# Cross-attention and ternary feed-forward block: query products three batches ahead, softmax maxima turned into rows, second feed-forward product with tokens on partitions

## The chip, the cores and the metric

One core of a Trainium2 chip. The metric is device microseconds of one execution, as the median of the runs.

## The reference, cut

```python
# x (32, 128, 128), context (32, 120, 128), mask (32, 1, 1, 120), 16 heads of 8, F = 512
def attention(query, key, mask):                      # key and value come from context
    Q = (query @ Wq.T + bq)  # -> (B, 16, 128, 8)
    K = (key @ Wk.T + bk)    # -> (B, 16, 120, 8)
    V = (key @ Wv.T + bv)
    scores = jnp.einsum('bhqd,bhkd->bhqk', Q, K) / sqrt(8)
    scores = jnp.where(mask == 0, -jnp.inf, scores)
    attn = jax.nn.softmax(scores, axis=-1)
    return jnp.einsum('bhqk,bhkd->bhqd', attn, V)     # -> (B, 128, 128)

def ternary_linear(x, w):
    alpha = jnp.mean(jnp.abs(w))
    w_t = jnp.sign(w) * (jnp.abs(w) > 0.5 * alpha)
    rms = jnp.sqrt(jnp.mean(x * x, axis=-1, keepdims=True))
    return (x / (rms + 1e-8)) @ w_t.T

def ffn(x, w_up, w_down):
    return ternary_linear(gelu(ternary_linear(x, w_up)), w_down)

x = x + tanh(g_xattn[0]) * attention(layernorm(x), context, mask)
x = x + tanh(g_ffn[0]) * ffn(layernorm(x), w_up, w_down)
```

## The kernel before

Batches are taken one at a time, and loads, layer norm and projections in quads of four batches. The scores are computed twice for each batch: with queries on partitions (`by_query`, for the maximum over keys, which VectorE reduces), and with keys on partitions (`by_key`, into the four banks `ps_k`), where `shift` adds the negated maximum by 16 products against the identity before ScalarE takes the exponential. `products` multiplies by the values, a copy and `turn_back` bring the result to tokens on partitions, and VectorE divides and adds it to `xs`. The maxima of batch t + 1 are taken while batch t is in its exponentials, and the projections of the next quad are spread over the batches, each through the one bank `ps_p`. After the last batch comes the feed-forward part by quads: `up`, Gelu, squares, `down` with features on partitions, a copy of its result (`ffn_t`), `turn_out`, and a scaled add on VectorE. Three of the four chunks of `down` are split into a rounded part (VectorE) and a rest (GpSimd), and multiplied as fp32r; the fourth is multiplied in fp32.

Of the kernel before, what the change touches and what calls it, by code (L numbers as in the profile page):

```python
# [5 lines left out]
F32 = mybir.dt.float32  # L6
# [10 lines left out]
F = 512  # L17
# [6 lines left out]
FS = 3  # L24
# [8 lines left out]
def flamingo_kernel(nc, x, context, mask, g_xattn, g_ffn, wq, bq, wk, bk, wv, bv, w_up, w_down, out):  # L33
# [5 lines left out]
    with ctx:  # L39
# [6 lines left out]
        def sem(name):  # L46
# [23 lines left out]
        masked_row = sb("masked_row", [1, QUADS, NB * KV])  # L70
# [20 lines left out]
        neg_max = sb("neg_max", [S, 2, H], BF16)  # L91
        probs = sb("probs", [KV, R, R, S])
# [22 lines left out]
        wd_t = sb("wd_t", [128, FC, D], F32R)  # L115
        y = sb("y", [S, NB, D])
        y_hi = sb("y_hi", [128, NB * S], F32R)
        y_lo = sb("y_lo", [128, NB * S], F32R)
# [3 lines left out]
        h_hi, h_lo = ([k[:, n * FS * NB * S:(n + 1) * FS * NB * S].rearrange("p (c t) -> p c t", c=FS)  # L122
                       for k in (k_rows[0][:], k_rows[1][:])] for n in range(2))
        ffn_t = sb("ffn_t", [D, NB * S])
        square_sum = sb("square_sum", [128, 2, NB * S])
        pair_sum = sb("pair_sum", [128, 2, NB * S])
# [13 lines left out]
        down_bank = ps_q[:, 0:512]  # L140
        back_bank = ps_q[:, 512:1024]
# [3 lines left out]
        ld_w = sem("ld_w")  # L145
# [15 lines left out]
        pad_ok = sem("pad_ok")  # L161
# [28 lines left out]
        qdiag_ok = [sem(f"qdiag_ok{p}") for p in range(2)]  # L190
        kdiag_ok = [sem(f"kdiag_ok{p}") for p in range(2)]
        s_ps = sem("s_ps")
        max_ok = sem("max_ok")
        st_ps = sem("st_ps")
# [24 lines left out]
        hhi_ok = sem("hhi_ok")  # L219
        hlo_ok = sem("hlo_ok")  # L220
        ft_ok = sem("ft_ok")
        back_ps = sem("back_ps")
# [16 lines left out]
        GELU0, SUM0, MEANSQ0, FT0, RES0 = FC, 1, 1, 1, 1  # L239
# [3 lines left out]
        task_at = {(0, 0): KP, (0, 1): XT, (1, 0): QP, (2, 0): VP, (3, 0): CT}  # L243
        first_bank_of = {CT: k_bank[0], KP: k_bank[1], VP: k_bank[2], XT: ps_p[:], QP: k_bank[3]}
        first_tasks = (CT, KP, VP, XT, QP)
# [16 lines left out]
        def quads_deep(eng, step):  # L262
            with eng.Fori(0, QUADS // 2 - 2) as it:
                for par in range(2):
                    step(it, par, 3)
            for last in range(4):
                step(QUADS // 2 - 2 + last // 2, last % 2, 3 - last)

        @block.sync
        def _(sp):  # L270
            def load_x(q, par):
                sp.dma_start(xs[:, bass.ds(q * NB + 1, NB), :], x[bass.ds(q * NB, NB)].rearrange("b s d -> s b d")) \
                    .then_inc(ld_x[par], 16)
# [5 lines left out]
            load_x(0, 0)  # L279
            load_context(0, 0)  # L280
            for n, g in enumerate((g_xattn, g_ffn)):
                sp.dma_start(gates[:, n:n + 1], g.rearrange("(o n) -> o n", o=1).to_broadcast([128, 1])) \
                    .then_inc(ld_gates, 16)
            for n, b in enumerate((bq, bk)):
                sp.dma_start(qk_bias_raw[:, n:n + 1], b.rearrange("(p o) -> p o", o=1)).then_inc(ld_qk_bias, 16)
            sp.dma_start(mask_rows[:], mask).then_inc(ld_masks, 16)
            sp.dma_start(mask_all[:], mask.rearrange("(q n) k -> q (n k)", n=NB)).then_inc(ld_mask_all, 16)
            load_context(1, 1)
            load_x(1, 1)
            sp.dma_start(v_bias[:], bv.rearrange("(o n) -> o n", o=1).to_broadcast([128, D])).then_inc(ld_v_bias, 16)  # L290

            def spread_k(q, par):
                sp.wait_ge(k_ok, q + 1)
                for u in range(PAIRS):
                    for n in range(R):
                        sp.dma_start(k_pairs[par][2 * n::2 * R, u, n, :].bitcast(F32),  # L296
                                     k_all[par][64 * u + n:64 * u + 64:R, :]).then_inc(kdiag_ok[par], 16)

            def spread_mask(q, par):
                for s in range(2):  # L300
                    sp.dma_start(k_pairs[par][64 * s + 1:64 * s + 2].bitcast(F32).rearrange("p u n c -> p (u n) c"),
                                 masked_row[:, bass.ds(q, 1), :].to_broadcast([1, PAIRS * R, NB * KV])) \
# [740 lines left out]
```

## Time and profile before

| | |
|---|---|
| Time, median of 3 | 293.51 us (292.42 to 294.56) |
| Profiled execution: its own time, span | 293.84 us, 292.0 us |
| Granted TensorE clock, mean | 0.965 |
| PE busy, weight loads | 242.0 us (83%), 149.1 us (51%) |
| DVE, ACT, POOL busy | 195.0 us (67%), 156.4 us (54%), 94.9 us (33%) |
| Chain that ended last | PE 49%, DVE 14%, ACT 13%, issue 9%, POOL 8%, SPq 4% |
| First exponential (`probs`) starts | 28.04 us |
| Last copy of an attention result (`att_t`) starts | 219.48 us |

PE is TensorE's matmuls, PEld its weight loads, DVE is VectorE, ACT ScalarE, POOL GpSimd, SPq the queue of SyncE that issues DMAs. The 32 batches lie between the last two rows, the beginning ahead of them, the feed-forward part behind them.

### The profile page before, as it was taken

Reading aid. Unit: us, or ns where it says so; the run is one execution under the profiler, and the core shown is the slowest. Engines: PE = TensorE matmul, PEld = TensorE weight load, DVE = VectorE, ACT = ScalarE, POOL = GpSimd, SP = SyncE. Lnnn points to the kernel's source line nnn. Section 1 sums busy time; section 2 is a strip of 40 time slices with the busy share of each in tenths; the row PEclk is TensorE's granted clock in tenths of the full one; section 3 lists DMA queues with packets and bytes.
Section 4 is the critical chain, followed back from the end, with each engine's and each line's share of the span. In section 5 each row is a group of like instructions: output and inputs, shape, how many; then the busy total and the mean of one; then the engine's idle time right before and its main releaser. Section 6 shows DMA issues by size and latency. Waiting matters only on the chain.

```text
span 292.0 us, 6762 instructions
## 1 busy us (share of the span) xinstructions
PE 242.0 (83%) x2448; PEld 149.1 (51%) x2448; DVE 195.0 (67%) x484; ACT 156.4 (54%) x230; POOL 94.9 (33%) x88
## 2 busy tenths in 40 slices
PE   3865988889997998898999899889885978787964
PEld 2553445446554455444644555545454755565742
DVE  7404456755756646675585665776867999999973
ACT  7331355544565464654556446454567756676730
POOL 6781001101100110110110011470205877777771
PEclk9997799999999999999999999999998699999995
DMA  5225032014005003202301200300000001111112
GB/s 126 60 74 173 19 85 81 2 47 136 2 34 142 4 21 88 70 6 71 103 0 36 74 0 25 88 2 0 2 2 0 0 2 36 36 36 36 36 38 72
DMA packets 19464, 13.62 MB, mean 47 GB/s; under 512 B 3048, under 2 KB 17272, under 8 KB 19448
## 3 DMA queue, kind: packets, MB, share of 16 engines
q1 hardware_dynamic: 19016, 13.21, 16.5%
q10 hardware_dynamic: 432, 0.20, 0.3%
q8 instruction: 10, 0.16, 0.2%
q14 instruction: 6, 0.05, 0.1%
HBM read 4.88 MB, written 2.10 MB: 24 GB/s over the span
## 4 chain that ended last, share of the span: by engine, by line
PE 49%; DVE 14%; ACT 13%; issue 9%; POOL 8%; SPq 4%; DMA 2%; DVEq 1%; ACTq 0%; POOLq 0%
PE ps_k L604 12%; PE ps_k L610 11%; ACT probs L501 11%; PE ps_o L619 6%; PE ps_q L596 5%; DVE pair_sum L969 4%; POOL rms L429 3%; PE ps_p L583 3%; PE ps_p L588 3%; PE ps_p L580 3%; PE ps_o L626 2%; DVE neg_max L800 2%; POOL k_rows L419 2%; DVE xs L1011 2%; SPq L296 2%
## 5 line engine op out<-in xcount | busy, mean ns | idle before, releaser
L800 DVE TENSOR_REDUCE neg_max<-ps_q 128x8 bf16<-128x960 f32 x64 | 73.8, 1153 | 28.4 <-PE ps_q L596 28.3
L501 ACT ACTIVATE probs<-ps_k,exp_bias_quad 120x1024 f32<-120x1024 f32 x64 | 70.7, 1112 | 15.3 <-PE ps_k L610 15.3
L604 PE MATMUL ps_k<-q_diag,k_all 32*120 32x512 f32 x256 | 36.3, 636 | 14.1 <-ACT probs L501 14.1
L619 PEld LDWEIGHTS ps_o<-probs,v_blocks 120*32 120x32 f32 x1024 | 24.3, 109 | 40.0 <-issue 35.8
L619 PE MATMUL ps_o<-probs,v_blocks 120*32 120x128 f32 x1024 | 41.4, 279 | 2.1 <-DVE att L812 1.4
L809 DVE RECIPROCAL inv_den<-ps_o 128x16 f32<-128x16 f32 x33 | 8.5, 258 | 50.6 <-PE ps_o L626 50.6
L519 ACT ACTIVATE att_t<-ps_o 128x256 f32<-128x256 f32 x32 | 12.3, 384 | 55.7 <-PE ps_o L619 55.7
L361 POOL TENSOR_TENSOR rstd<-var_eps,minus_half 128x4 f32<-128x4 f32 x8 | 8.2, 1020 | 101.4 <-DVE var_eps L791 101.2
L419 POOL TENSOR_TENSOR k_rows<-act_h,k_rows 128x512 fp32r<-128x512 f32 x24 | 33.9, 1440 | 16.5 <-DVE k_rows L964 16.5
L610 PE MATMUL ps_k<-ident_b,neg_max 128*120 128x128 bf16 x512 | 36.4, 225 | 0.3 <-DVE neg_max L800 0.3
L596 PE MATMUL ps_q<-k_rows,q_pairs 64*128 64x480 f32 x128 | 31.5, 488 | 5.9 <-DMA q_diag<-q_all 3.4
L610 PEld LDWEIGHTS ps_k<-ident_b,neg_max 128*120 128x120 bf16 x512 | 31.7, 135 | 6.9 <-issue 6.4
L365 POOL TENSOR_TENSOR xs<-xs,gated_bias 128x512 f32 (+1 forms) x8 | 10.2, 1273 | 39.5 <-DVE xn L795 39.4
L527 ACT ACTIVATE act_h<-ps_k 128x512 f32<-128x512 f32 x32 | 16.8, 602 | 10.9 <-PE ps_k L726 10.9
L596 PEld LDWEIGHTS ps_q<-k_rows,q_pairs 64*128 64x128 f32 x128 | 12.1, 186 | 19.1 <-issue 11.9
L604 PEld LDWEIGHTS ps_k<-q_diag,k_all 32*120 32x120 f32 x256 | 9.6, 176 | 22.9 <-ACT probs L501 21.7
L969 DVE TENSOR_TENSOR pair_sum<-squares 128x512 f32<-128x512 f32 x16 | 21.2, 1362 | 0.0
L725 PE MATMUL ps_k<-y_hi,wu_t 128*128 128x512 f32 x32 | 14.3, 446 | 4.2 <-DVE y_lo L912 3.4
L533 ACT ACTIVATE squares<-act_h 128x512 f32<-128x512 f32 x32 | 17.5, 627 | 0.0
L429 POOL TENSOR_TENSOR rms<-mean_sq,half 128x4 f32<-128x4 f32 x8 | 12.1, 1513 | 10.5 <-DVE mean_sq L990 10.5
L745 PE MATMUL ps_q<-k_rows,wd_t 128*128 128x512 f32 x24 | 13.8, 577 | 0.0
L726 PE MATMUL ps_k<-y_lo,wu_t 128*128 128x512 f32 x32 | 13.5, 421 | 0.0
(135 smaller groups left out, 365.1 us busy)
## 6 DMA issues: line engine op xcount, KB each, us to landing
xs<-in_x SPq DMA_DIRECT2D x8, 256.0 KB, 3.6
q_pairs<-q_all SPq DMA_DIRECT2D x16, 128.0 KB, 2.3
q_diag<-q_all SPq DMA_DIRECT2D x32, 64.0 KB, 1.9
context_in<-in_ctx SPq DMA_DIRECT2D x8, 240.0 KB, 4.1
k_rows<-k_all SPq DMA_DIRECT2D x64, 30.0 KB
out<-xs SPq DMA_DIRECT2D x7, 256.0 KB, 2.3
k_rows<-masked_row SPq DMA_DIRECT2D x16, 15.0 KB
wu_raw<-in_L_ffn_w_up SPq DMA_DIRECT2D x1, 256.0 KB, 3.2
```

The lines of the kernel that those rows point to most:

```text
L419: pool.tensor_tensor(h_lo[par][:, c, :], act_h[par][:, c, :], h_hi[par][:, c, :].bitcast(F32), ALU.subtract).then_inc(hlo_ok, 1)
L429: pool.tensor_tensor(rms[:], mean_sq[:], half[:, 0:NB], ALU.pow).then_inc(rms_ok, 1)
L501: act.activation(probs[:, 2 * u:2 * u + 2].rearrange("p r n s -> p (r n s)"), ps_k[0:KV, u * 1024:(u + 1) * 1024], ACT.Exp, bias=exp_bias_ ...
L527: act.activation(act_h[par][:, c, :], k_bank[c], ACT.Gelu).then_inc(gelu_ok, 1)
L533: act.activation(squares[:, c, :], act_h[par][:, c, :], ACT.Square).then_inc(sq_ok, 1)
L596: mm = pe.matmul(ps_q[:, s * 512:s * 512 + R * KV], q_pairs[par][rows, u, b * S:(b + 1) * S], k_pairs[par][rows, u, :, b * KV:(b + 1) * KV ...
L604: pe.matmul(k_bank[r][0:KV], k_all[par][rows, b * KV:(b + 1) * KV], q_diag[par][rows, :, b * S:(b + 1) * S], start=True, stop=False)
L610: mm = pe.matmul(k_bank[r][0:KV, n * S:(n + 1) * S], neg_max[:, b % 2, R * r + n:R * r + n + 1].to_broadcast([S, KV]), ident_b[:], start=F ...
L619: mm = pe.matmul(ps_o[32 * j:32 * j + 32, u * S:(u + 1) * S], v_blocks[par][:, b, h, :], probs[:, h // R, h % R, :], start=(a == 0), stop= ...
L725: pe.matmul(k_bank[c], w, y_hi[:], start=True, stop=False)
L800: dve.tensor_reduce(neg_max[:, b % 2, 8 * u:8 * u + 8].rearrange("p (r n) -> p r n", r=2), ps_q[:].rearrange("p (r c) -> p r c", r=2)[:, : ...
L969: dve.tensor_tensor(pair_sum[:, n, :], squares[:, 2 * n, :], squares[:, 2 * n + 1, :], ALU.add) \
```

## The change

- `by_query` and its maxima run three batches ahead of the exponentials (one before), and projections two quads ahead. `probs` and `y_hi`, `y_lo` have two buffers.
- The maxima of a batch are turned once into rows (`turn_maxima`, 4 small products, and a copy on ScalarE, `max_rows`). `shift` takes 16 products from four rows each, one row group for each bank, against the selector `row_of`; it is issued for all four banks, and both exponentials wait for the whole of it.
- `by_key` and `shift` of batch t + 1 are issued straight after the exponentials of batch t, ahead of the value products of batch t.
- The second feed-forward product has tokens on partitions: the activations are the stationary operand, 128 x 128, in fp32, the weights move, and tanh of the gate is multiplied into the weights. The rounded and rest parts, the copy `ffn_t` and `turn_out` are gone.
- The beginning is rewritten: weights by one semaphore each, the order of the first projections, the clearing of buffers shared out differently over the engines, the scatter of queries and keys issued on two queues with keys first, and the first batch's second `by_query` in two of the `ps_k` banks. Two of the first evacuations go to VectorE.

```diff
```

## Rows read from the trace of the kernel before

**Rows 1.** Busy time of each engine from 120 to 150 us; timeline of PE and ACT.

```profile
core 0: us, PE busy (x) PEld busy (x) DVE busy (x) ACT busy (x) POOL busy (x), PEclk, DMA share, GB/s
120.00:150.00 30.00, 27.09 (x350) 15.59 (x348) 18.57 (x46) 16.11 (x21) 3.44 (x4) 1.00 0.17 44
...
126.07 1.10 PE L610 MATMUL ps_k<-ident_b,neg_max 128*120 128x128 bf16 x16
...
130.57 1.13 PE L604 MATMUL ps_k<-q_diag,k_all 32*120 32x512 f32 x8 [0.18 <-ACT probs L501]
...
132.21 0.96 PEld L610 LDWEIGHTS ps_k<-ident_b,neg_max 128*120 128x120 bf16 x16 [0.20 <-issue]
```

**Rows 2.** Timeline of the beginning.

```profile
24.47 0.48 PE L596 MATMUL ps_q<-k_rows,q_pairs 64*128 64x480 f32 x2 [3.36 <-DMA q_diag<-q_all]
```

**Rows 3.** Timeline: a wait early in the feed-forward part; one value projection.

```profile
225.07 0.79 PE L725 MATMUL ps_k<-y_hi,wu_t 128*128 128x512 f32 x1 [3.44 <-DVE y_lo L912]
...
140.10 1.13 PE L588 MATMUL ps_p<-w_t,context_t 128*120 128x128 f32 x8
```

More of the change, by code:

```diff
@@ L160, in flamingo_kernel @@
         vones_ok = sem("vones_ok")
-        pad_ok = sem("pad_ok")
+        pad_ok = [sem(f"pad_ok{p}") for p in range(2)]
         tanh_ok = sem("tanh_ok")
@@ L292, in spread_k @@
[L292 to L302, printed above, removed]
-                        .then_inc(kdiag_ok[par], 16)
@@ L646, in _ @@
+            pe.wait_ge(max_ok, 2)
+            turn_maxima(0).then_inc(maxt_ps, 1)
+            diag_of_quad(0, 1)
             by_key(0, 0)
-            pe.wait_ge(max_ok, 1)
-            by_query(0, 0, 1)
+            pe.wait_ge(rowof_ok, 1)
+            pe.wait_ge(maxrows_ok, 1)
+            shift()
+            pe.wait_ge(max_ok, 3)
+            by_query(1, 0, 1)
+            pe.wait_ge(q_ok, 2)
+            prepare(VP, 1, 0, 1, ps_p[:])
+            pe.wait_ge(ones_ok, 1)
+            for n in range(2):
+                pe.matmul(ps_o[:, n * S:(n + 1) * S], ones[:], ones[:], start=True, stop=True)
@@ L650, in turn_y, with turn_weights @@
+            pe.wait_ge(max_ok, 4)
+            turn_maxima(1).then_inc(o_ps, O0)
+            by_query(2, 0, 0)
+            pe.wait_ge(max_ok, 5)
+            by_query(2, 0, 1)
+            def turn_weights(n):
+                pe.wait_ge(tern_ok, n + 1)
+                for c in range(FC):
+                    mm = pe.transpose(ps_p[:, c * 128:(c + 1) * 128], tern[:, n, c * 128:(c + 1) * 128], ident[:])
+                mm.then_inc(ternt_ps, 1)
             def turn_y(q):
@@ new lines, in step @@
+                    more = [ahead or b + n < NB for n in range(4)]
+                    pe.wait_ge(exp_ok, EXP0 + PAIRS * (t + 1))
+                    if more[1]:
+                        if b == 3:
+                            diag_of_quad(pars[1], k + par + 1)
+                        by_key((b + 1) % NB, pars[1])
+                        pe.wait_ge(maxrows_ok, t + 2)
+                        shift()
+                    if more[2]:
+                        pe.wait_ge(max_ok, PAIRS * (t + 3))
@@ new lines, in step @@
+                    if more[3] and b in early_query:
+                        if b == 1:
+                            first_of_quad(pars[3], k + par + 1)
+                        by_query((b + 3) % NB, pars[3], 0)
+                    if ahead == 1 and b == 0:
+                        pe.wait_ge(o_ok, t + 1)
+                        pe.wait_ge(abs_ok, 2)
+                        pe.matmul(abs_total, ones[:], abs_sum[:], start=True, stop=True).then_inc(abs_ps, 1)
+                    turn_back(t)
@@ L701, in step @@
+                    if ahead == 0 and b == 2:
+                        pe.wait_ge(ylo_ok, 1)
+                        turn_y(1)
+                    if more[3] and b not in early_query:
+                        if b == 1:
+                            first_of_quad(pars[3], k + par + 1)
+                        by_query((b + 3) % NB, pars[3], 0)
                     pe.wait_ge(att_ok, t + 1)
```

778 lines of the change are left out of this document (431 added, 347 removed).

## The prediction

> In the attention loop TensorE is the limit: it is busy 27.09 of 30 us at full clock, and a batch takes about 6 us (192 us for 32), although VectorE and ScalarE are busy only some 60% and 54% of it [rows 1]. What is left of its idle time are waits within the batch: `by_key` waits for the second exponential, the first products wait for the division. The change orders the work so that TensorE always has something ready. By itself it saves little of TensorE's work: `shift` costs 1.10 us a batch, and in four row groups I expect some 0.65 us, as the row-grouped `by_key` shows overlap; turning the maxima gives 0.2 us back. The new ring, exponentials 2.2 us, ScalarE's evacuation and two copies 1.2 us beside `by_key` 1.13 us [rows 1], then `shift` and handovers about 0.9 us, is some 4.5 us and stays below TensorE's own 5.1 to 5.2 us. With leftover waits I put a batch at 5.4 us: 0.6 us x 32 = 19 us less.
>
> The beginning: the first `by_query` starts at 24.47 us, released by the scatter of queries, which comes behind all keys [rows 2]. Earlier keys and two queues should bring the first exponential forward by 6 us.
>
> The feed-forward part: early on TensorE waits 3.44 us for the one `y_lo` buffer, at a reduced clock; the second buffer removes about 4 us. In the steady part the splitting on VectorE and GpSimd goes, which also slow one another, but the fp32 product costs four value projections, 4 x 1.13 = 4.5 us a quad less overlap [rows 3], for 3.2 plus 0.65 us of `down` and `turn_out`. TensorE then binds at 7.2 us instead of 7.7 us: 3 us over six quads.
>
> Sum: 293.5 - 19 - 6 - 4 - 3 = 261.5 us; I say 263 for a lower clock somewhere.
>
> The strongest way to the other side: the fused `shift`, which holds back both exponentials, and the extra copy on ScalarE put that ring on the critical path at 6.2 us a batch, and fp32 `down` lengthens a quad by 1.5 us; against the gains at the beginning that ends at 302 us.
>
> Predicted 263 us, range 253 to 276; faster by over 1%: 0.93, within 1%: 0.03, slower: 0.04.

## The result and the profile after

The kernel after takes 241.74 us (239.93 to 243.71), against 293.24 us before in the same comparison: ratio 0.822, 95% interval 0.816 to 0.828. That is 51.5 us less, faster than the lower end of the range given (253 us).

| | before | after |
|---|---|---|
| Profiled execution, span | 292.0 us | 238.1 us |
| PE busy | 242.0 us (83%) | 215.1 us (90%) |
| DVE, ACT, POOL busy | 195.0, 156.4, 94.9 us | 179.4, 151.2, 54.3 us |
| Granted TensorE clock, mean | 0.965 | 0.983 |
| Beginning: up to the first exponential | 28.0 us | 22.2 us |
| Loop: from there to the last copy of an attention result (`att_t`) | 191.5 us | 156.1 us |
| Feed-forward part: the rest | 72.5 us | 59.8 us |

The three stretches give 5.8, 35.4 and 12.7 us, 53.9 us of span in all: the two profiled executions took 293.8 and 239.9 us.

Busy times in the loop and in the steady feed-forward part of the kernel after (span of the window, then each engine's busy time, granted clock, DMA share, GB/s); the first answers to the window row in [rows 1], 27.09 of 30 us at a period of about 6 us:

```profile
120.00:150.00 30.00, 28.36 (x460) 17.56 (x452) 23.06 (x46) 20.23 (x33) 1.59 (x3) 1.00 0.13 41
...
190.00:225.00 35.00, 35.00 (x271) 32.95 (x270) 26.02 (x71) 24.95 (x48) 6.02 (x10) 1.00 0.14 40
```

TensorE has no idle time left in the second, and little in the first. In the steady part of the loop a group of four batches takes 24.10 us before and 18.58 us after (`by_key` of one batch and of the fourth after it start at 118.83 and 142.93 us before, at 66.31 and 84.89 us after), so a batch takes 6.02 and 4.64 us. The same columns from 60 to 150 us, before:

```profile
60.00:150.00 90.00, 81.00 (x1004) 46.31 (x1004) 55.96 (x141) 48.48 (x63) 8.29 (x10) 1.00 0.21 58
```

and after:

```profile
60.00:150.00 90.00, 86.84 (x1383) 53.22 (x1378) 72.00 (x166) 62.96 (x101) 8.83 (x12) 1.00 0.19 56
```

Of the 6.02 us TensorE is busy for 5.42 us and idle for 0.60 us; of the 4.64 us it is busy for 4.48 us and idle for 0.16 us. Most of the gain is work that TensorE no longer does.

The chain of work that ended last shows what a batch consisted of. Before (start, duration, what; two batches start at 119.96 and 125.56):

```profile
119.96 0.57 PE ps_o L619 x16
120.53 1.03 PE ps_k L610 x16
121.57 0.22 PE ps_o L626 x2
...
122.20 0.57 PE ps_p L576 x4
...
122.94 0.33 issue
123.27 1.12 ACT probs L501
124.39 0.04 issue
124.43 1.13 PE ps_k L604 x8
125.56 0.57 PE ps_o L619 x16
```

And after (one batch):

```profile
103.47 1.06 PE ps_k L667 x8
104.54 0.23 PE ps_k L680 x16
104.76 0.41 PE ps_o L695 x2
105.17 0.44 PE ps_p L634 x4
105.61 0.41 PE ps_q L659 x2
106.02 1.01 PE ps_o L688 x32
107.03 0.06 PE ps_o L673 x4
```

Three things differ. The shift (`L610` before, `L680` after) holds TensorE for 0.23 us instead of 1.03 us, plus 0.06 us for the turning of the maxima (`L673`). The value products are one group of 32 instructions (`L688`, 1.01 us) instead of two groups of 16 (`L619`, 0.57 us each). And before, the chain leaves TensorE: a projection (`L576`), its evacuation between the two exponentials, then the second exponential, 122.78 to 124.43, 1.65 us. TensorE was not idle in all of that: beside it ran 16 instructions of the value products (from 122.69 us) and a `by_query` (from 123.53 us), and it waited 0.19 and 0.41 us, 0.60 us in all. After, the chain of this batch holds nothing but TensorE, and from 30 to 170 us ScalarE has no part of it; VectorE has, 7 us of the 110 up to 140 us and 17 of the last 30, 8 of these the maxima (`neg_max`). The exponentials of the kernel after start at 104.81, 109.39, 113.91 and, twelve batches after the first, at 160.51: 4.64 us a batch.

This is the core of the diff:

```diff
...
-        neg_max = sb("neg_max", [S, 2, H], BF16)
-        probs = sb("probs", [KV, R, R, S])
+
+
+        neg_max = [sb(f"neg_max{p}", [S, R, 32], BF16) for p in range(2)]
+        max_rows = sb("max_rows", [128, S], BF16)
+        row_of = sb("row_of", [128, R, KV], BF16)
+        row_sum = sb("row_sum", [128, R])
+        probs = [sb(f"probs{p}", [KV, R, R, S]) for p in range(2)]
         att_t = sb("att_t", [128, 2, S])
...
-        y_hi = sb("y_hi", [128, NB * S], F32R)
-        y_lo = sb("y_lo", [128, NB * S], F32R)
+        y_hi = [sb(f"y_hi{p}", [128, NB * S], F32R) for p in range(2)]
+        y_lo = [sb(f"y_lo{p}", [128, NB * S], F32R) for p in range(2)]
         act_h = [sb(f"act_h{p}", [128, FC, NB * S]) for p in range(2)]
         squares = sb("squares", [128, FC, NB * S])
-
-        h_hi, h_lo = ([k[:, n * FS * NB * S:(n + 1) * FS * NB * S].rearrange("p (c t) -> p c t", c=FS)
-                       for k in (k_rows[0][:], k_rows[1][:])] for n in range(2))
-        ffn_t = sb("ffn_t", [D, NB * S])
         square_sum = sb("square_sum", [128, 2, NB * S])
-        pair_sum = sb("pair_sum", [128, 2, NB * S])
+        pair_sum = tern_neg
...
-        task_at = {(0, 0): KP, (0, 1): XT, (1, 0): QP, (2, 0): VP, (3, 0): CT}
-        first_bank_of = {CT: k_bank[0], KP: k_bank[1], VP: k_bank[2], XT: ps_p[:], QP: k_bank[3]}
-        first_tasks = (CT, KP, VP, XT, QP)
+        before_products = {0: XT, 1: QP, 2: KP}
+        after_products = {0: CT, 3: VP}
+
+
+        early_query = (1, 2)
+        first_tasks = ((CT, 0, ps_p[:]), (KP, 0, k_bank[1]), (XT, 0, k_bank[0]), (QP, 0, k_bank[3]),
+                       (VP, 0, k_bank[2]), (CT, 1, k_bank[0]), (XT, 1, k_bank[1]), (KP, 1, ps_p[:]))
+
+        by_vector = ((CT, 1), (XT, 1))
+
+        spare_pair = ps_k[:, 2 * 512:4 * 512]
...
-            def low_parts(q, par):
-                for c in range(FS):
-                    pool.wait_ge(hhi_ok, FS * q + c + 1)
-                    pool.tensor_tensor(h_lo[par][:, c, :], act_h[par][:, c, :], h_hi[par][:, c, :].bitcast(F32),
-                                       ALU.subtract).then_inc(hlo_ok, 1)
...
+            def out_of_bank(t):
+
+                act.wait_ge(o_ps, O0 + t)
+                act.activation(att_t[:].rearrange("p a s -> p (a s)"), ps_o[:, 0:2 * S], ACT.Copy).then_inc(o_ok, 1)
+
+            def maxima_to_rows():
+                act.activation(max_rows[:], turned_max, ACT.Copy).then_inc(maxrows_ok, 1)
+
+            act.wait_ge(maxt_ps, 1)
+            maxima_to_rows()
             def step(k, par, ahead):
                 q = 2 * k + par
...
                     t = NB * q + b
                     if b == 0:
                         act.wait_ge(bquad_ok, q + 1)
+                    act.wait_ge(st_ps, t + 1)
+
+                    late = (b - 1) % NB
+                    more = ahead >= (2 if b else 1)
                     for u in range(PAIRS):
-                        act.wait_ge(st_ps, PAIRS * t + u + 1)
-                        act.activation(probs[:, 2 * u:2 * u + 2].rearrange("p r n s -> p (r n s)"),
+                        act.activation(probs[b % 2][:, 2 * u:2 * u + 2].rearrange("p r n s -> p (r n s)"),
                                        ps_k[0:KV, u * 1024:(u + 1) * 1024], ACT.Exp,
                                        bias=exp_bias_quad[par][:, b:b + 1], scale=SCALE).then_inc(exp_ok, 1)
-                        task = task_at.get((b, u))
-                        if task == CT:
-                            if ahead == 2:
-                                evacuate(task, q + 2, par, ps_p[:])
-                        elif task and ahead:
-                            evacuate(task, q + 1, 1 - par, ps_p[:])
...
+                        if u == 0 and more and late == 0:
+                            evacuate(XT, q + 2, par, ps_p[:])
+                    if more and late == 1:
+                        act.wait_ge(diag_ok[1 - par], 16 * R * (k + par + 1))
+                        evacuate(QP, q + 2, par, ps_p[:])
+                    if more and late == 2:
+                        evacuate(KP, q + 2, par, ps_p[:])
...
-                    act.wait_ge(o_ps, t + 1)
-                    act.activation(att_t[:].rearrange("p a s -> p (a s)"), ps_o[:, 0:2 * S], ACT.Copy) \
-                        .then_inc(o_ok, 1)
+                    out_of_bank(t)
+                    if ahead or b < 3:
+                        maxima_to_rows()
+                    if more and late == 0:
+                        evacuate(CT, q + 2, par, ps_p[:])
+                    if more and late == 3:
+                        evacuate(VP, q + 1, 1 - par, ps_p[:])
...
-                act.wait_ge(down_ps, q + 1)
-                act.activation(ffn_t[:], down_bank, ACT.Copy, scale=tanh_g[:, 1:2]).then_inc(ft_ok, 1)
             quads(act, stage)
...
-            def shift(b, u):
-                for r in (2 * u, 2 * u + 1):
-                    for n in range(R):
-                        mm = pe.matmul(k_bank[r][0:KV, n * S:(n + 1) * S],
-                                       neg_max[:, b % 2, R * r + n:R * r + n + 1].to_broadcast([S, KV]),
-                                       ident_b[:], start=False, stop=(n == R - 1))
+            def turn_maxima(b):
+
+                for r in range(R):
+                    mm = pe.matmul(turned_max[32 * r:32 * r + 32], neg_max[b % 2][:, r, :], ident_b[:], start=True, stop=True)
+                return mm
+
+            def shift():
+                for n in range(R):
+                    for r in range(R):
+                        rows = slice(32 * r, 32 * r + R)
+                        mm = pe.matmul(k_bank[r][0:KV, n * S:(n + 1) * S], row_of[rows, n, :], max_rows[rows, :],
+                                       start=False, stop=(n == R - 1))
                 mm.then_inc(st_ps, 1)
...
                 for b in range(NB):
                     t = NB * q + b
-                    more = b < 3 or ahead
-                    nb, npar = (b + 1, par) if b < 3 else (0, 1 - par)
+                    pars = [(par + (b + n) // NB) % 2 for n in range(4)]
+                    more = [ahead or b + n < NB for n in range(4)]
+                    pe.wait_ge(exp_ok, EXP0 + PAIRS * (t + 1))
+                    if more[1]:
+                        if b == 3:
+                            diag_of_quad(pars[1], k + par + 1)
+                        by_key((b + 1) % NB, pars[1])
+                        pe.wait_ge(maxrows_ok, t + 2)
+                        shift()
+                    if more[2]:
+                        pe.wait_ge(max_ok, PAIRS * (t + 3))
+                    if more[3] and b in early_query:
+                        if b == 1:
+                            first_of_quad(pars[3], k + par + 1)
+                        by_query((b + 3) % NB, pars[3], 0)
...
+                    turn_back(t)
+                    if b in before_products and ahead >= 2:
+                        next_task(before_products[b], q + 2, k + 1, par)
...
-                    for u in range(PAIRS):
-                        pe.wait_ge(max_ok, PAIRS * t + u + 1)
-                        shift(b, u)
-                    turn_back(t)
-                    if more:
-                        if b == 3:
-                            pe.wait_ge(kdiag_ok[npar], 16 * (PAIRS * R + 2) * (k + par + 1))
-                            pe.wait_ge(qdiag_ok[npar], 16 * (R + PAIRS) * (k + par + 1))
-                        by_query(nb, npar, 0)
-                    next_task(task_at.get((b, 0)), k, par, ahead)
+                        pe.wait_ge(ternt_ok, 1)
+                        turn_weights(1)
...
+                    if more[3] and b not in early_query:
+                        if b == 1:
+                            first_of_quad(pars[3], k + par + 1)
+                        by_query((b + 3) % NB, pars[3], 0)
                     pe.wait_ge(att_ok, t + 1)
                     if b == 0:
                         pe.wait_ge(v_ok, q + 1)
-                    products(b, par, 0)
-                    if more:
-                        pe.wait_ge(max_ok, PAIRS * t + 3)
-                        by_query(nb, npar, 1)
-                    next_task(task_at.get((b, 1)), k, par, ahead)
...
-                    pe.wait_ge(exp_ok, EXP0 + PAIRS * t + 2)
-                    if more:
-                        by_key(nb, npar)
-                    products(b, par, 1).then_inc(o_ps, 1)
+                    for u in range(PAIRS):
+                        mm = products(b, par, u)
+                    if more[2]:
+                        mm = turn_maxima(b + 2)
+                    mm.then_inc(o_ps, 1)
+                    if b in after_products and ahead >= 2:
+                        next_task(after_products[b], q + 2, k + 1, par)
+                    if more[3]:
+                        if b == 1:
+                            rest_of_quad(pars[3], k + par + 1)
+                        pe.wait_ge(max_ok, PAIRS * (t + 3) + 1)
+                        by_query((b + 3) % NB, pars[3], 1)
             quads(pe, step)
...
-            def up(q):
+            def up(q, par):
                 pe.wait_ge(yhi_ok, q + 1)
                 pe.wait_ge(ylo_ok, q + 1)
                 for c in range(FC):
                     w = wu_t[:, c * 128:(c + 1) * 128]
                     pe.wait_ge(gelu_ok, FC * q + c + 1)
-                    pe.matmul(k_bank[c], w, y_hi[:], start=True, stop=False)
-                    pe.matmul(k_bank[c], w, y_lo[:], start=False, stop=True).then_inc(up_ps, 1)
-
-            def sum_squares(b, par):
-                return pe.matmul(ps_o[:, b:b + 1], square_sum[:, par, b * S:(b + 1) * S],
-                                 ones[:, 0:1], start=True, stop=True)
-
-            def down(q, par, last=False):
-                pe.wait_ge(ft_ok, FT0 + q)
-                for c in range(FS, FC):
-                    pe.wait_ge(gelu_ok, GELU0 + FC * q + c + 1)
-                    pe.matmul(down_bank, wd_t[:, c, :].bitcast(F32), act_h[par][:, c, :], start=(c == FS), stop=False)
+                    pe.matmul(k_bank[c], w, y_hi[par][:], start=True, stop=False)
+                    pe.matmul(k_bank[c], w, y_lo[par][:], start=False, stop=True).then_inc(up_ps, 1)
+
+            def sum_squares(q, par):
                 pe.wait_ge(sqsum_ok, SUM0 + q + 1)
                 pe.wait_ge(meansq_ok, MEANSQ0 + q)
-                if last:
-                    for b in range(NB):
-                        mm = sum_squares(b, par)
-                    mm.then_inc(ssq_ps, 1)
-                for c in range(FS):
-                    pe.wait_ge(hhi_ok, FS * q + c + 1)
-                    pe.matmul(down_bank, wd_t[:, c, :], h_hi[par][:, c, :], start=False, stop=False)
-                    pe.wait_ge(hlo_ok, FS * q + c + 1)
-                    mm = pe.matmul(down_bank, wd_t[:, c, :], h_lo[par][:, c, :], start=False, stop=(c == FS - 1))
-                    if c < FS - 1 and not last:
-                        sum_squares(c, par)
+                for b in range(NB):
+                    mm = pe.matmul(ps_o[:, b:b + 1], square_sum[:, par, b * S:(b + 1) * S], ones[:, 0:1],
+                                   start=True, stop=True)
+                mm.then_inc(ssq_ps, 1)
+
+            def down(q, par, n):
+
+                pe.wait_ge(gelu_ok, GELU0 + FC * (q + 1))
+                pe.wait_ge(res_ok, RES0 + NB * (q - 1) + 2 * (n + 1))
+                for b in (2 * n, 2 * n + 1):
+                    for c in range(FC):
+                        mm = pe.matmul(ps_q[:, n * 512 + (b % 2) * D:n * 512 + (b % 2 + 1) * D],
+                                       act_h[par][:, c, b * S:(b + 1) * S], wd_t[:, c, :],
+                                       start=(c == 0), stop=(c == FC - 1))
                 mm.then_inc(down_ps, 1)
-                if not last:
-                    for b in range(FS - 1, NB):
-                        mm = sum_squares(b, par)
-                    mm.then_inc(ssq_ps, 1)
-
-            def turn_out(q):
-                pe.wait_ge(ft_ok, FT0 + q + 1)
-                pe.wait_ge(res_ok, RES0 + NB * q)
-                for b in range(NB):
-                    mm = pe.transpose(back_bank[:, b * D:(b + 1) * D], ffn_t[:, b * S:(b + 1) * S], ident[:])
-                mm.then_inc(back_ps, 1)
-
-            up(0)
+
+            up(0, 0)
             turn_back(B)
-            turn_y(1)
             pe.wait_ge(att_ok, B + 1)
             def stage(k, par, ahead):
                 q = 2 * k + par
                 if ahead:
-                    up(q + 1)
+                    up(q + 1, 1 - par)
                 if ahead == 2:
                     turn_y(q + 2)
-                down(q, par, last=(ahead == 0))
-                turn_out(q)
+                down(q, par, 0)
+                sum_squares(q, par)
+                down(q, par, 1)
             quads(pe, stage)
...
-                    more = b < 3 or ahead
+                    if ahead == 1 and b == 0:
+
+                        dve.wait_ge(t_ps, t + 1)
+                        thresholds()
                     finish(t)
-                    if more:
-                        maximum(t + 1, b + 1, 0)
                     if b == 1:
                         dve.wait_ge(xb_ok, q + 1)
-                    if ahead == 2 and b == 2:
-                        dve.wait_ge(stats_ok, NB * (q + 3))
-                    residual(t)
-                    if more:
-                        maximum(t + 1, b + 1, 1)
+                    if b not in early_query:
+                        residual(t)
+                    if ahead or b < 1:
+                        maximum(t + 3, b + 3, 0)
+                    if b in early_query:
+                        residual(t)
+                    if ahead >= 3 and b == 0:
+                        measure_x(q + 3, ld_x_late[1 - par], k + par + 1, (0, 1))
+                    if ahead >= 3 and b == 3:
+                        normalise(q + 3, (2, 3))
+                    if ahead >= 3 and b == 1:
+                        dve.wait_ge(stats_ok, NB * (q + 4))
+                    if ahead or b < 1:
+                        maximum(t + 3, b + 3, 1)
                     measure(t)
-                    if ahead == 2 and b:
-                        if b == 3:
-                            dve.wait_ge(xt_ps, q + 2)
-                        normalise(q + 2, k + 1, par, b - 1)
+                    if ahead >= 3 and b == 0:
+                        measure_x(q + 3, ld_x_late[1 - par], k + par + 1, (2, 3))
+                    if ahead >= 3 and b == 1:
+                        moments_of_x(q + 3)
+                    if ahead >= 3 and b == 2:
+                        normalise(q + 3, (0, 1))
...
             def stage(k, par, ahead):
                 q = 2 * k + par
-                if ahead:
-                    mean_squares(q)
-                if ahead == 3:
-                    dve.wait_ge(yt_ps, q + 3)
-                    norm(q + 3)
-                if ahead >= 2:
-                    high_parts(q + 2, par)
                 dve.wait_ge(rmse_ok, q + 1)
-                if ahead == 0:
-                    dve.wait_ge(res_ok, RES0 + NB * q)
+                dve.wait_ge(res_ok, RES0 + NB * q)
                 dve.reciprocal(rms_inv[:], rms_eps[:]).then_inc(rinv_ok, 1)
                 dve.wait_ge(rinv_ok, q + 1)
-                if ahead == 1:
-                    mean_squares(q + 1)
-                dve.wait_ge(back_ps, q + 1)
                 for b in range(NB):
-                    dve.scalar_tensor_tensor(out=xs[:, q * NB + b + 1, :], in0=back_bank[:, b * D:(b + 1) * D],
+                    if b % 2 == 0:
+                        dve.wait_ge(down_ps, 2 * q + b // 2 + 1)
+                    dve.scalar_tensor_tensor(out=xs[:, q * NB + b + 1, :],
+                                             in0=ps_q[:, (b // 2) * 512 + (b % 2) * D:(b // 2) * 512 + (b % 2 + 1) * D],
                                              scalar=rms_inv[:, b:b + 1], in1=xs[:, q * NB + b + 1, :],
                                              op0=ALU.mult, op1=ALU.add).then_inc(res_ok, 1)
-                if ahead == 3:
-                    low_part(q + 3)
-                if ahead >= 2:
-                    add_squares(q + 2, par)
+                if ahead:
+                    add_squares(q + 1, 1 - par)
+                if ahead >= 3:
+                    low_part(q + 3, 1 - par)
+                if ahead:
+                    mean_squares(q + 1)
+                if ahead >= 4:
+                    next_norm(q + 4)
             quads_deep(dve, stage)
...```

## The experiments

Each kernel is told by its edit and measured beside the kernel before (293.2 to 294.2 us); the kernel after stands at 241.7 us. The stretches are read from each trace in the way of the table above. The two kernels with something issued later and the one with the shift over the whole array were run once each.

| kernel | time | beginning | loop | feed-forward |
|---|---|---|---|---|
| before | 293.2 | 28.0 | 191.5 | 72.5 |
| after | 241.7 | 22.2 | 156.1 | 59.8 |
| after, shift of before | 258.6 | 23.1 | 172.3 | 60.8 |
| after, shift over the whole array | 260.7 | 24.0 | 173.4 | 61.5 |
| after, only the shift issued later | 264.5 | 22.3 | 178.8 | 61.5 |
| after, `by_key` and shift issued later | 380.2 | 22.3 | 294.9 | 61.2 |
| before, second product of after | 284.0 | 28.2 | 191.4 | 63.1 |

### The shift of before in the kernel after

```diff
-            def shift():
-                for n in range(R):
-                    for r in range(R):
-                        rows = slice(32 * r, 32 * r + R)
-                        mm = pe.matmul(k_bank[r][0:KV, n * S:(n + 1) * S], row_of[rows, n, :], max_rows[rows, :],
+            def shift(t):
+                for r in range(R):
+                    for n in range(R):
+                        mm = pe.matmul(k_bank[r][0:KV, n * S:(n + 1) * S],
+                                       neg_max[t % 2][:, r, n:n + 1].to_broadcast([S, KV]), ident_b[:],
                                        start=False, stop=(n == R - 1))
...
-                        mm = turn_maxima(b + 2)
...
-                        maxima_to_rows()
```

> The kernel after with the shift of before: 16 products of a 128-row broadcast of the negated maximum against the identity, no turning of the maxima and no copy to rows; order, buffers, beginning and feed-forward part stay those of after. Theory A (TensorE is the limit of the loop, 94% busy from 30 to 170 us, so its work counts in full): in the traces the old shift holds TensorE for 0.94 us (126.07 to 127.01) and the new one, with the turning, for some 0.26 + 0.17 us, so a batch takes 0.5 us more, 16 us in all: about 257 us. Theory B (the new order alone brings the gain and the cheaper shift falls into slack): within 4 us of after, at most 246 us.

Measured: 258.63 us, ratio to before 0.880 (0.875 to 0.884). The loop takes 172.3 us, 16.2 us more than after, and TensorE is busy 136.29 of 140 us from 30 to 170 us. Theory A holds, theory B falls. It also says what the rest of the change is worth in the loop with the old shift: 191.5 - 172.3 = 19.2 us. From 60 to 150 us:

```profile
60.00:150.00 90.00, 88.95 (x1156) 54.91 (x1153) 64.63 (x154) 52.65 (x72) 9.84 (x13) 1.00 0.18 53
```

A group of four batches takes 21.00 us (value products of two batches four apart start at 67.10 and 88.10 us), so a batch takes 5.25 us: TensorE is busy for 5.19 us of it and idle for 0.06 us. Against the kernel before the idle time of a batch has fallen by 0.54 us and TensorE's work by 0.23 us. The value products alone account for 0.2 us: 19.3 us for 15 batches before, 18.4 us for 17 batches here.

### The shift over the whole array

```diff
-        row_of = sb("row_of", [128, R, KV], BF16)
+        row_of = sb("row_of", [128, R, R, KV], BF16)
...
-                        rows = slice(32 * r, 32 * r + R)
-                        mm = pe.matmul(k_bank[r][0:KV, n * S:(n + 1) * S], row_of[rows, n, :], max_rows[rows, :],
+                        mm = pe.matmul(k_bank[r][0:KV, n * S:(n + 1) * S], row_of[:, r, n, :], max_rows[:],
```

> The kernel after, with the 16 products of the shift taken over all 128 rows (selector of 128 rows, the other rows of max_rows are zero) instead of four rows in each of four row groups; three more copies on VectorE build the larger selector at the beginning, about 1 us. Theory A with its reason (the shift is cheap because products in four row groups run at the same time): the shift goes back from 0.26 to about 0.9 us, a batch to 5.3 us, and the kernel to about 262 us. Rival (it is cheap for another reason, such as the operands being plain rows instead of a broadcast of one column, or because it is issued in one piece): within 3 us of after.

Measured: 260.73 us in one run. The timeline shows `by_key`, the shift and the next TensorE work (start, duration, engine; the last bracket is the idle time ahead), first of this kernel:

```profile
123.48 1.14 PE L666 MATMUL ps_k<-q_diag,k_all 32*120 32x512 f32 x8
...
124.54 0.97 PEld L678 LDWEIGHTS ps_k<-max_rows,row_of 128*120 128x120 bf16 x16 [0.76 <-ACT max_rows L538]
124.54 1.10 PE L678 MATMUL ps_k<-max_rows,row_of 128*120 128x128 bf16 x16
...
125.57 0.48 PE L658 MATMUL ps_q<-k_rows,q_pairs 64*128 64x480 f32 x2
```

and of the kernel after:

```profile
103.41 1.13 PE L667 MATMUL ps_k<-q_diag,k_all 32*120 32x512 f32 x8
...
103.93 0.15 PEld L680 LDWEIGHTS ps_k<-max_rows,row_of 4*120 4x120 bf16 x4 [0.23 <-issue]
...
104.36 0.40 PE L680 MATMUL ps_k<-max_rows,row_of 4*120 4x128 bf16 x16
...
104.73 0.44 PE L695 MATMUL ps_o<-ident,att_t 128*128 128x128 f32 x2
```

The same 16 products of 128 columns take 1.03 us from their start to the next instruction over the whole array, and 0.37 us in four row groups. In the groups their first weights are also loaded (103.93) while `by_key`, in the same groups, still runs; over the whole array they come only as it ends (124.54). So neither maxima as plain rows nor the selector make the shift cheap: with both kept, the whole gain of the shift is gone.

The run changes two things at once, four rows to 128 and four groups to one. The start times of the single products in the two traces tell them apart. In the row groups four products start within 0.02 us (104.361, 104.368, 104.375, 104.381), and each group starts its next one 0.055 to 0.060 us later; over the whole array one product starts every 0.055 us. So a product of four rows is not quicker than one of 128, but four start together: 16 starts take 0.19 us instead of 0.89 us. That leaves some 0.1 us for the early weight load: the first product starts 0.41 us after the last start of a `by_key` product in the groups, and 0.52 us after it over the whole array.

### Only the shift issued later

```diff
                     if more[1]:
                         by_key((b + 1) % NB, pars[1])
-                        pe.wait_ge(maxrows_ok, t + 2)
-                        shift()
...
+                    if more[1]:
+                        pe.wait_ge(maxrows_ok, t + 2)
...
                     turn_back(t)
...
+                    if more[1]:
+                        shift()
                     pe.wait_ge(att_ok, t + 1)
```

> The kernel after, with by_key of batch t + 1 still straight behind the exponentials, and only the shift moved: behind turn_back, the projection and the by_query of the iteration, ahead of the value products; TensorE waits for the copy of the maxima ahead of turn_back. No work is added and TensorE has work ready in the exponentials (value products, turning, the last by_query). Theory C (the ring exponentials, by_key, shift, exponentials is the second limit, and what is put into it counts once the ring is longer than TensorE's own 4.65 us): the ring is 2.1 us of exponentials, 1.1 us of by_key, 1.5 to 2.4 us of the work moved in, 0.3 us of shift and 0.5 us of handovers, 5.5 to 6.3 us a batch, and the kernel 270 to 290 us. Theory A alone (only TensorE's work counts): 242 to 246 us. If the granted clock falls as it did with the shift and by_key both moved (0.75 of full speed), the time is above both.

Measured: 264.48 us in one run, 22.7 us more than after, below the 270 to 290 us of theory C and far above theory A. From 30 to 170 us TensorE is busy 122.25 of 140 us, at a granted clock of 1.00. In the chain of this kernel the exponentials are back:

```profile
127.83 0.41 PE ps_q L659 x2
128.25 0.37 PE ps_o L695 x2
128.62 0.81 PE ps_p L646 x2
129.42 0.40 PE ps_k L680 x16
...
129.84 2.13 ACT probs L555 x2
```

The first three rows are the work that now stands between `by_key` and the shift: 1.6 us, for which the expectation took 1.5 to 2.4 us. Exponentials of one quad start at 102.83, 108.14, 112.65 and 118.28 us, and the next quad at 124.53: 5.4 us a batch against 4.64 us. So 1.6 us of work put ahead of a 0.4 us piece lengthens a batch by 0.8 us, though no work was added. From 60 to 150 us ScalarE holds 16.8 us of this chain and nothing in the kernel after; VectorE holds 9.3 us and 10.9 us.

### by_key and shift both issued later

```diff
-                    if more[1]:
-                        if b == 3:
-                            diag_of_quad(pars[1], k + par + 1)
-                        by_key((b + 1) % NB, pars[1])
-                        pe.wait_ge(maxrows_ok, t + 2)
-                        shift()
...
+                    if more[1]:
+                        pe.wait_ge(maxrows_ok, t + 2)
...
                     turn_back(t)
...
                     mm.then_inc(o_ps, 1)
+                    if more[1]:
+                        if b == 3:
+                            diag_of_quad(pars[1], k + par + 1)
+                        by_key((b + 1) % NB, pars[1])
+                        shift()
```

> The kernel after, with by_key and shift of batch t + 1 issued behind the value products of batch t and the turning of the maxima instead of ahead of them; TensorE also waits for the copy of the maxima ahead of turn_back, as the bank demands. No work is added. Theory A alone (only TensorE's work per batch counts): 242 to 248 us. Theory C (the place of by_key and shift directly behind the exponentials is what hides ScalarE's 2.1 us of exponentials behind TensorE's other work): TensorE then idles in the exponentials, a batch takes 6 to 6.5 us, and the kernel 285 to 300 us, though all else runs three batches ahead.

Measured: 380.22 us in one run, far over the 285 to 300 us of theory C, in whose direction it went. Most of the missing part is the clock. From 60 to 100 us (columns as above) TensorE is at a granted clock of 0.67:

```profile
60.00:100.00 40.00, 30.63 (x324) 17.95 (x319) 16.80 (x40) 12.81 (x21) 2.94 (x4) 0.67 0.13 37
```

The value products (x32), 1.08 us in the kernel after, are in the chain here with 1.87 us, and a batch takes 130.03 - 120.58 = 9.45 us. An estimate from these rows: TensorE is busy for 30.63 of 40 us, 7.2 us of a batch, which would be 4.8 us at the full clock; 2.4 us less in each of 32 batches is 77 us, and leaves some 303 us. The run does not price the order alone, since the clock fell with it; only the run with the shift moved does.

### The second product of after in the kernel before

```diff
-                pe.wait_ge(ft_ok, FT0 + q)
-                for c in range(FS, FC):
-                    pe.matmul(down_bank, wd_t[:, c, :].bitcast(F32), act_h[par][:, c, :], start=(c == FS), stop=False)
...
+                for b in (2 * n, 2 * n + 1):
+                    for c in range(FC):
+                        mm = pe.matmul(ps_q[:, n * 512 + (b % 2) * D:n * 512 + (b % 2 + 1) * D],
+                                       act_h[par][:, c, b * S:(b + 1) * S], wd_t[:, c, :],
+                                       start=(c == 0), stop=(c == FC - 1))
...
-                down(q, par, last=(ahead == 0))
-                turn_out(q)
+                down(q, par, 0)
+                sum_squares(q, par)
+                down(q, par, 1)
...
-                if ahead >= 2:
-                    high_parts(q + 2, par)
...
-                if ahead >= 2:
-                    low_parts(q + 2, par)
```

> The kernel before with only the second feed-forward product of after: activations stationary in fp32, tokens on partitions, gate in the weights, no rounded and rest parts, no ffn_t, no turn_out; one buffer each of y_hi and y_lo as before, loop and beginning as before. Theory D (VectorE, 41.85 of 45 us busy from 235 to 280 us and slowed by GpSimd's subtractions, set the period of the feed-forward part): the period falls from 7.9 us to about 6.8 us, TensorE becomes the limit, and the kernel takes about 284 us. Rival (the product alone is neutral, as the fp32 passes take what the splitting gives back, and the gain of the part comes from the second y buffers and the order): 290 to 294 us.

Measured: 284.04 us, ratio 0.967 (0.961 to 0.973). Theory D holds. The feed-forward part falls from 72.5 to 63.1 us, which is 9.4 of the 12.7 us of the whole change. Groups of VectorE from 235 to 275 us, before and in this kernel (line, engine, operation, shapes, count, busy us, mean ns):

```profile
L969 DVE TENSOR_TENSOR pair_sum<-squares 128x512 f32<-128x512 f32 x11 | 15.4, 1437 | 0.0
```

```profile
L936 DVE TENSOR_TENSOR pair_sum<-squares 128x512 f32<-128x512 f32 x12 | 8.3, 691 | 4.5 <-ACT squares L523 4.5
```

The same addition takes 1437 ns beside GpSimd's subtractions and 691 ns without them. VectorE's idle time comes back, and the engine with work left is TensorE, 37.83 of 40 us. Part of the 9.4 us is the clock: from 220 to 230 us the granted clock was 0.69 before and 1.00 in this kernel, and the eight products of `up` behind the wait told next took 0.43 us each before and 0.23 us here, 1.6 us for the eight. The wait that [rows 3] puts on the `y_lo` buffer shrinks too, though there is still only one: in this kernel it is

```profile
223.39 0.49 PE L713 MATMUL ps_k<-y_hi,wu_t 128*128 128x512 f32 x1 [1.63 <-DVE y_lo L885]
```

1.63 us instead of 3.44 us.

### The profile page after: what moved, and what is told of

Its sections match the earlier page's. It is cut to its first block, busy times and chain, and to the rows that moved or that the text cites. A ratio compares the mean times of both kernels' runs of the same rounds, so it can differ in the third digit from the quotient of the medians.

```text
span 238.1 us, 7193 instructions
## 1 busy us (share of the span) xinstructions
PE 215.1 (90%) x2754; PEld 151.2 (63%) x2754; DVE 179.4 (75%) x465; ACT 151.2 (64%) x253; POOL 54.3 (23%) x64
## 4 chain that ended last, share of the span: by engine, by line
PE 69%; DVE 19%; issue 5%; DMA 2%; SPq 1%; POOL 1%; ACT 1%; DVEq 0%; POOLq 0%
PE ps_o L688 12%; PE ps_q L871 10%; PE ps_k L667 10%; PE ps_q L659 9%; DVE neg_max L914 5%; PE ps_o L695 4%; PE ps_k L854 3%; PE ps_k L855 3%; DVE xn L909 3%; PE ps_o L861 3%; PE ps_p L651 3%; PE ps_p L643 2%; PE ps_k L680 2%; PE ps_p L646 2%; DVE att L926 2%
## 5 line engine op out<-in xcount | busy, mean ns | idle before, releaser
L555 ACT ACTIVATE probs<-ps_k,exp_bias_quad 120x1024 f32<-120x1024 f32 x64 | 68.5, 1111 | 38.2 <-PE ps_k L680 38.2
L688 PE MATMUL ps_o<-probs,v_blocks 120*32 120x128 f32 x1024 | 36.0, 283 | 5.8 <-DVE att L926 5.8
L688 PEld LDWEIGHTS ps_o<-probs,v_blocks 120*32 120x32 f32 x1024 | 27.0, 113 | 20.2 <-DVE att L926 18.6
L667 PE MATMUL ps_k<-q_diag,k_all 32*120 32x512 f32 x256 | 36.3, 636 | 0.0
L659 PE MATMUL ps_q<-k_rows,q_pairs 64*128 64x480 f32 x126 | 30.7, 484 | 2.9 <-DVE neg_max L914 2.6
L871 PE MATMUL ps_q<-wd_t,act_h 128*128 128x128 f32 x256 | 31.9, 278 | 0.7 <-DVE xs L1153 0.7
L871 PEld LDWEIGHTS ps_q<-wd_t,act_h 128*128 128x128 f32 x256 | 29.9, 192 | 0.9 <-issue 0.8
L680 PEld LDWEIGHTS ps_k<-max_rows,row_of 4*120 4x120 bf16 x512 | 13.0, 128 | 16.5 <-issue 12.9
L659 PEld LDWEIGHTS ps_q<-k_rows,q_pairs 64*128 64x128 f32 x126 | 11.9, 184 | 12.5 <-DVE neg_max L914 5.8
L536 ACT ACTIVATE att_t<-ps_o 128x256 f32<-128x256 f32 x33 | 12.7, 385 | 9.1 <-PE ps_o L673 5.6
L458 POOL TENSOR_TENSOR rms<-mean_sq,half 128x4 f32<-128x4 f32 x8 | 8.2, 1023 | 39.2 <-DVE mean_sq L1130 39.2
L396 POOL TENSOR_TENSOR xs<-xs,gated_bias 128x512 f32<-128x512 f32 (+1 forms) x8 | 10.1, 1271 | 30.5 <-DVE xn L909 30.5
L695 PE MATMUL ps_o<-ident,att_t 128*128 128x128 f32 x66 | 14.6, 303 | 0.7 <-ACT att_t L536 0.7
L435 POOL TENSOR_TENSOR root<-var,half 128x4 f32<-128x4 f32 (+1 forms) x3 | 6.3, 2116 | 37.1 <-DVE var L1030 37.1
L667 PEld LDWEIGHTS ps_k<-q_diag,k_all 32*120 32x120 f32 x256 | 9.6, 176 | 7.1 <-issue 6.8
L680 PE MATMUL ps_k<-max_rows,row_of 4*120 4x128 bf16 x512 | 12.9, 214 | 0.0
```

Source lines behind the costliest of these rows:

```text
L536: act.activation(att_t[:].rearrange("p a s -> p (a s)"), ps_o[:, 0:2 * S], ACT.Copy).then_inc(o_ok, 1)
L555: act.activation(probs[b % 2][:, 2 * u:2 * u + 2].rearrange("p r n s -> p (r n s)"), ps_k[0:KV, u * 1024:(u + 1) * 1024], ACT.Exp, bias=ex ...
L659: mm = pe.matmul(banks[:, s * 512:s * 512 + R * KV], q_pairs[par][rows, u, b * S:(b + 1) * S], k_pairs[par][rows, u, :, b * KV:(b + 1) * K ...
L667: pe.matmul(k_bank[r][0:KV], k_all[par][rows, b * KV:(b + 1) * KV], q_diag[par][rows, :, b * S:(b + 1) * S], start=True, stop=False)
L680: mm = pe.matmul(k_bank[r][0:KV, n * S:(n + 1) * S], row_of[rows, n, :], max_rows[rows, :], start=False, stop=(n == R - 1))
L688: mm = pe.matmul(ps_o[32 * j:32 * j + 32, u * S:(u + 1) * S], v_blocks[par][:, b, h, :], probs[b % 2][:, h // R, h % R, :], start=(a == 0) ...
```

## Why the prediction was wrong: TensorE's own work in a batch was put at 5.1 to 5.2 us and is 4.5 us

The prediction was 263 us, range 253 to 276; the kernel takes 241.7 us. The direction and the limits it named were right: TensorE bounds the loop, and after the change the feed-forward part too. The beginning came out as forecast. The terms of the loop and of the feed-forward part were too small, the loop's by nearly half.

**The main cause of the 51.5 us.** The loop over the 32 batches fell from 191.5 to 156.1 us of span, 35.4 us, mainly because TensorE has less to do in a batch. In the steady part (60 to 150 us) a batch took 6.02 us before, 5.42 us of it TensorE's work and 0.60 us its idle time; it takes 4.64 us after, 4.48 us of work and 0.16 us idle. 16 to 17 us of the 35.4 us come from the shift of the scores, the 16 small products that subtract the maxima, which now run in four row groups of the array: with the old shift put back in the new kernel, and all else kept, the kernel took 258.6 us instead of 241.7 us. The other 19.2 us come from the rest of the reordering. With the old shift in place a batch takes 5.25 us: the order has taken away 0.54 us of TensorE's 0.60 us of idle time, and 0.23 us of its work.

**The step that failed: TensorE's own work in a batch.** The prediction said that the change by itself saves little of TensorE's work, took 5.1 to 5.2 us of it for a batch, and with leftover waits 5.4 us. The waits were about right (0.2 to 0.3 us left, against 0.16 us). The work was not: it is 4.48 us. The larger part of the miss is the shift. It was put at 0.65 us, beside 0.2 us for turning the maxima, against 1.10 us before, so 0.25 us a batch, 8 us in all. In the chain of work that ended last the old one holds TensorE for 1.03 us, the new one for 0.23 us and the turning for 0.06 us, and putting the old shift back cost 16.9 us. The prediction's argument, the overlap in row groups, was right; its price was not. The smaller part, 0.23 us a batch, it had at nothing: the value products were issued in two groups of 16 instructions and are now one group of 32, which takes 1.08 us a batch instead of 1.29 us.

**Why the shift is cheap.** With the same maxima as rows and the same kind of selector, but over all 128 rows of the array, the kernel took 260.7 us in one run, so the gain was gone. By the start times a product of four rows is no quicker than one of 128 rows: one starts every 0.055 us over the whole array, and a row group also starts its next after 0.055 to 0.060 us. But four start together. The Trainium skill, TensorE: Matmul & The Clock Gate, "Why this matters for your kernels", states that a product of 32 rows alone takes as long as one of 128 and that the gain is tiles running at once; the two traces agree (16 products take 1.03 us over the whole array and 0.37 us in the groups, from the first start to the next instruction). The Trainium skill, TensorE: Matmul & The Clock Gate, "Step-by-step: what each phase is for", states that a weight load is pulled ahead of running products when the row groups do not conflict or when it goes to the background weight buffer. In the groups the shift's first weights start to load 0.52 us after `by_key`, the work ahead of them, began, and over the whole array 1.06 us after it. Both use the same row groups here, and which of the two conditions held no run shows.

**What the new order took away.** The prediction named the wait for the second exponential and counted TensorE's idle 2.91 of 30 us as what waits can cost. That was the right account: 0.60 us a batch is 19 us for 32 batches, and the order took away most of it. The chain of work that ended last suggests more. Before, it leaves TensorE for 1.65 us of a batch, for the evacuation of a projection and the second exponential behind it, and 32 times that would be 53 us; but TensorE did other work of the batch in all but 0.60 us of that time. Which of the lead of three batches, the joined groups and the second `probs` buffer brings how much of the 19.2 us was not tried one by one.

**The start and the end of the loop.** 32 batches of 4.64 us are 148.5 us, and the loop takes 156.1 us. From 150 to 180 us TensorE is busy only 23.17 of 30 us, and from 140 to 170 us VectorE holds 17 us of the chain, 8 of them the maxima. Before, 32 batches of 6.02 us were about the whole loop. What binds the last batches was not tried.

**The ring of exponentials: right that it stays below TensorE's work, and shorter than forecast.** The prediction expected 4.5 us for the ring from the exponentials through `by_key` (the scores with keys on partitions) and the shift to the next exponentials. In the kernel after, two exponentials in a row take 2.12 us (109.39 to 111.51 us), `by_key` and the shift 1.36 us (112.51 to 113.87 us) and the handovers some 0.08 us, 3.6 us in all; with an evacuation between the exponentials it is 4.1 us. TensorE starts `by_key` 1.0 us after the exponentials have ended, 0.6 us where the evacuation stands between. With only the shift issued 1.6 us later in the batch that margin is gone: the kernel took 264.5 us in one run, 22.7 us more, and the exponentials are in the chain of work that ended last. So the way in which the prediction saw the change losing, this ring on the critical path, is real, and the order of the change avoids it: `by_key` and the shift stand first behind the exponentials.

**The feed-forward part: 12.7 us instead of 7.** The prediction named VectorE and GpSimd slowing one another, but let TensorE's work set the gain from a period of 7.7 us to 7.2 us. The periods of a quad are 7.87 us before (residual additions at 239.79, 247.65 and 255.52 us) and 6.76 us after (first products at 188.50, 195.27 and 202.03 us). Before, the limit was VectorE, busy 41.85 of 45 us, in a chain that also ran through GpSimd (from 225 to 285 us the addition of squares on VectorE held 20% of it, one square root on GpSimd 17%); that addition took 1437 ns. In the kernel before with only the second product exchanged the addition took 691 ns and the kernel 284.0 us instead of 293 to 294 us. The Trainium skill, SBUF — State Buffer, "Who interferes with whom", states that a VectorE instruction with two SBUF inputs contends with a GpSimd instruction that reads SBUF; the two traces agree. The mis-sized term on TensorE's side is the fp32 product: 16 blocks of 128 x 128 were put at 4.5 us a quad less overlap, and take 3.58 us (two halves of 1.79 us, 190.88 to 192.67 and 193.48 to 195.27 us). The price had been taken from value projections, which hold TensorE for 1.06 us for every 8 instructions, where this product has 16 in 1.79 us; the reason stays open.

**The second y buffer was given too much.** Of the 4 us that the prediction gave it, part goes to the splitting: without the splitting, and still with one buffer, the early wait fell from 3.44 to 1.63 us. Three casts of the splitting (2.16 us from 222.06 us on) stood ahead of `y_lo` on VectorE. Part of the gain there is also the clock, granted at 0.69 from 220 to 230 us before and at 1.00 without the splitting. Double buffers, order and all else together leave 63.1 - 59.8 = 3.3 us for the feed-forward part.

**The beginning: right in size.** 6 us were forecast, and the first exponential starts at 22.20 us instead of 28.04 us. The first `by_query` comes 7.2 us earlier (17.23 instead of 24.47 us), and the way from it to the exponential is 1.4 us longer. What earlier keys and two queues bring each was not tried alone.

The sum of the misses: 16.4 us in the loop, about half of it the shift, and 5.7 us in the feed-forward part, less 0.2 us at the beginning, 21.9 us. Taken from the 261.5 us of the prediction's sum that is 239.6 us; the profiled execution took 239.9 us.

## What to carry to other kernels

Where one engine is the limit but idles a tenth of the time, keep two accounts for a single iteration: its idle time and its own work. A new order can take away the idle time, and a little work where groups are joined; it can't take away what the chain spends on another engine while the first has other work. Here the chain left TensorE for 1.65 us of a batch, its idle time was 0.60 us, and the order gained 0.6 us a batch over the loop. The rest has to come out of the engine's own work, which is to be priced piece by piece. Ring and order have to be judged together: the producer of what the other engine waits for goes first behind its release; here 1.6 us of work put ahead of it made a batch 0.8 us longer. Small products that only select or broadcast rows are worth spreading over row groups; and a large elementwise split on two engines that slow one another should be priced with both running.

## What the runs showed of the hardware that was not expected

- Sixteen products of 128 columns in four row groups, behind others in the same groups, cost 0.23 us in the chain, against 1.03 us over the whole array. Each group starts a product every 0.055 to 0.060 us, as the whole array does, whether it has four rows or 128.
- With `by_key` and the shift moved behind the value products, TensorE waited 1.3 to 2.9 us at a time for ScalarE or VectorE (60 to 100 us), and the granted clock of the loop fell to 0.67 there, a mean between the levels of 1.2 and 2.4 GHz, with the value products at 1.87 us instead of 1.08 us. With the shift alone moved it idled too, 17.75 of 140 us, in waits of at most 0.74 us, and the clock stayed at 1.00. The first kernel took 380.2 us, the second 264.5 us.
- A VectorE addition of 128 x 512 fp32 elements from SBUF took 1437 ns beside GpSimd's subtractions and 691 ns without.
